# Score stacks with their rows renumbered: a restacking transfer that writes stepped partitions in place of 16 neighbours

## The chip, the cores and the metric

The kernel runs on one core of one Trainium2 chip. The metric is the device time of one launch in microseconds, lower is better. The core has five engines with queues of their own (TensorE, VectorE, ScalarE, GpSimd, called POOL in the profile, and SyncE, called SP, which here only issues transfers) and 16 DMA engines that all of them share.

## The reference, cut to what matters

Two blocks are computed on x, 16 batches of 512 tokens with 256 features, with scales, shifts and gates drawn from a condition vector:

```python
h = _layernorm(x, axis=-1) * (1 + ca) + sa
x = x + ga * _L0_attn_ref(h, W_Q, W_K, W_V, W_O)          # 16 heads of 16, rope, causal softmax over tokens
h = _layernorm(x, axis=-1) * (1 + cb) + sb
x = x + gb * _L0_ffn_ref(h, ...)
...
# _L0_ffn_ref: attention over the 16 heads of one token, then 8 gated experts
att = jnp.einsum('bthd,btgd->bthg', q, k) / np.sqrt(HD)
att = jax.nn.softmax(att, axis=-1)
out = jnp.einsum('bthg,btgd->bthd', att, v).reshape(b, t, D)
x = x + (out @ Wo + bo)
h2 = _rmsnorm(x, gamma2)
gate = jax.nn.softmax(h2 @ Wg + bg, axis=-1)
return x + jnp.einsum('btd,edf,bte->btf', h2, We, gate)
```

## The kernel before, in words

The kernel makes two passes over the 16 batches, one for each block, with a set-up ahead of each. Every pass is a software pipeline: a round of an engine holds work of several batches at once, and each engine runs through its own list of steps, tied to the others by semaphores only.

**Split numbers.** A product of float32 accuracy is made from a high and a low part of each operand: high by high, high by low, low by high. For the scores, with a depth of 16 per head, the three products are stacked along the contraction: three blocks of 16 rows (`PRODUCTS = 3`, `Q_PARTS`, `K_PARTS` name the part in each block) give the sum in one matmul. Query and key stacks are laid out by transfers, called restacking here.

**Pass one (attention over tokens).** The high and low parts lie in `e_hi`, `e_lo` with 64 partitions for a group of four heads. `restack` (line 231) writes for a group and a batch six transfers of 128 KB, each from 64 source partitions to 16 rows of `q_st` or `k_st`, rows `r * DK` to `(r + 1) * DK`. The scores (line 491, `unit_scores`) contract rows 0 to 95 (`KS_ROWS`); the transposed scores (line 504, `unit_scores_t`) contract one row more, row 96 (`M_ROW`), which holds ones in `k_st` and in `q_st` the negated maxima, brought there by a transfer of their own (`keep_max`). Before the pass, `setup_one` fills `k_st` with zeros (line 669), then row 96 with ones (line 670, a second `memset` of one partition), both on VectorE, ahead of the rest of its set-up; POOL fills `q_st` with zeros.

**Pass two (attention over the heads of a token, experts).** Tokens are taken in two halves u; half u owns rows 0 to 63 or 64 to 127 of `q_stage` and `k_stage` (`ROWS`). `restack` (line 862) brings the three blocks of 16 rows per half, 256 KB a transfer, from all 128 source partitions: six transfers for the queries, six for the keys. Rows 48 to 55 hold a pattern that masks all pairs of different tokens (`G_ROW`, written once in `setup_two`, line 1543), row 56 (`T_ROW`) the negated maxima. ScalarE copies the stages chunk by chunk into `q_fin`, `k_fin` (line 1161). The scores (line 1324) contract 56 rows of each half, the transposed scores (line 1340) 57.

The work of SyncE in a round b of pass two sets the order of the transfers on its one queue (`a_round` after line 884): store the outputs of batch b - 3; move the attention outputs of b - 1 (line 888); store `xf`; the maxima of the first half of the chunks (`maxima_in`, line 870); the twelve restacking transfers of batch b + 1 (line 862); the maxima of the second half (line 870, from `max_rows` to `q_fin`, four transfers of 4 KB); the load of `x2` (line 908); the loads of `xf` and `mod_bc` for b + 2 (lines 912, 914).

```python
if attention:
    maxima_in(b, 0)
...
    restack(b + 1, q_stage, Q_PARTS, q_p, q_hi, q_lo, q_stacked)
    restack(b + 1, k_stage, K_PARTS, k_p, k_hi, k_lo, k_stacked)
if attention:
    maxima_in(b, 1)
...
    sp.dma_start(x2[:, :, :], xf_d[bass.ds(b - 1, 1)]....)
```

Who waits for these: TensorE's `scores_t` of chunk 4 waits for the second maxima (`max_in`); VectorE's `output_step` (line 993, step 11 of 16) waits for `x2` and for TensorE's products with `wo` (line 91, `wo_done`), which wait for POOL's `o_lo`. VectorE's additions to `x2`, its copies of the outputs (line 1075) and its expert sums (line 1044) stand behind that wait, then the norm of batch b + 2 (lines 953 to 964, behind `xf` and `mod_bc`). TensorE's expert products (line 1454) wait for VectorE's and ScalarE's expert sums. In the fill of pass two (round -1) only restack, loads and norm are there.

Of the kernel before, what the change touches and what calls it, by code (L numbers as in the profile page):

```python
# [15 lines left out]
F32 = mybir.dt.float32  # L16
# [6 lines left out]
P = 128  # L23
B, S, D = 16, 512, 256
H, DK = 16, 16
# [4 lines left out]
TG = P // H  # L30
# [5 lines left out]
MASKED = -1e30  # L36
STACK = 4 * DK

KS_ROWS = 96
M_ROW = 96  # L40
Q_PARTS, K_PARTS = (0, 0, 1), (0, 1, 0)
PRODUCTS = len(Q_PARTS)
RESTACKS = 16 * 2 * PRODUCTS
# [24 lines left out]
    SUMS_AT[max(2 * _j + 1, 2)] += [_j]  # L68
    SUMS_AT[CH + 2 * _j + 1] += [NT + 2 * _j, NT + 2 * _j + 1]
ROWS = (0, P // 2)  # L70
G_ROW = PRODUCTS * DK
T_ROW = G_ROW + TG

# [63 lines left out]
def pass_one(nc, ctx, ps, ident, minus_half, x, w_q, w_k, w_v, w_o, c, wmod, ident_c, mask_c, cos_c, sin_c, x1_d,  # L139
# [22 lines left out]
    q_st, k_st = sb("q_st", [P, H, S], F32R), sb("k_st", [P, H, S], F32R)  # L162
# [60 lines left out]
    with nc.Block() as block:  # L223
        @block.sync
        def _(sp):
            def restack(b, g):

                rows, heads = slice(4 * DK * (g % 2), 4 * DK * (g % 2 + 1)), slice(4 * g, 4 * g + 4)
                for r in range(PRODUCTS):
                    for st, parts, blk in ((q_st, Q_PARTS, g // 2), (k_st, K_PARTS, ND + g // 2)):  # L230
                        sp.dma_start(st[r * DK:(r + 1) * DK, heads, :].bitcast(F32),
                                     (e_hi, e_lo)[parts[r]][rows, blk, :].bitcast(F32)).then_inc(stacked[g].sem, 16)

            def move_outputs(b, t):
# [233 lines left out]
        def _(pe):  # L468
# [13 lines left out]
            def unit_scores(b, s):  # L482
# [7 lines left out]
                for k in range(heads):  # L490
                    pe.matmul(dst[:, k * n:(k + 1) * n], q_st[0:KS_ROWS, 4 * g + h + k, qb * P:n],  # L491
                              k_st[0:KS_ROWS, 4 * g + h + k, 0:n], start=k == 0, stop=False)
                masked(dst, width, heads, qb * P, 0).then_inc(score_done.sem, 1)
# [109 lines left out]
def setup_one(nc, ps, ident, minus_half, w_q, w_k, w_v, w_o, c, wmod, ident_c, mask_c, cos_c, sin_c, mod_d, wqkv_hi,  # L603
              wqkv_lo, wout_hi, wout_lo, ident_b, mask_b, cos, sin, q_st, k_st, v_aug, room):

    with ExitStack() as ctx:
# [20 lines left out]
        with nc.Block() as block:  # L627
# [32 lines left out]
            def _(dve):  # L660
                steps = [0]

                def step(ins):

                    steps[0] += 1
                    ins.then_inc(dve_step, 1)
                    dve.wait_ge(dve_step, steps[0])

                step(dve.memset(k_st[:, :, :].bitcast(F32), 0.0))
                step(dve.memset(k_st[M_ROW:M_ROW + 1, :, :].bitcast(F32), 1.0))  # L670
                dve.wait_ge(loaded, 16 * 8)
                for ot in range(ND):
                    for t in range(ND):
# [67 lines left out]
def pass_two(nc, ctx, ps, ident, minus_half, x1_d, mod_d, xf_d, gamma1, wq, bq, wdown, bdown, wup, bup, wo, bo, gamma2,  # L741
# [110 lines left out]
    with nc.Block() as block:  # L852
        @block.sync
        def _(sp):
            def restack(b, stage, parts, src, high, low, stacked):

                for part, ready in ((0, high), (1, low)):
                    sp.wait_ge(ready.sem, ready.at(b, ND))
                    for r in [r for r in range(PRODUCTS) if parts[r] == part]:
                        for u in range(2):  # L860
                            first = ROWS[u] + r * DK
                            sp.dma_start(stage[first:first + DK, :, :].bitcast(F32),  # L862
                                         src[part][:, u, :, :].bitcast(F32)).then_inc(stacked.sem, 16)

            def maxima_in(b, h):
# [434 lines left out]
        def _(pe):  # L1300
# [12 lines left out]
            def scores(b, i):  # L1313

                pe.wait_ge(q_relaid.sem, q_relaid.at(b, i + 1))
                pe.wait_ge(k_relaid.sem, k_relaid.at(b, i + 1))
                if i == 0:
                    pe.wait_ge(exp_done.sem, exp_done.at(b - 1, 2 * CH))
                for j in range(4):
                    for u in range(2):  # L1320
                        if i and j == 0:
                            pe.wait_ge(max_done.sem, max_done.at(b, 2 * i - 1 + u))
                        rows, cols = slice(ROWS[u], ROWS[u] + T_ROW), slice(j * P, (j + 1) * P)
                        last = pe.matmul(ps[:, S_BANK + u, cols], q_fin[rows, i, cols], k_fin[rows, i, cols],  # L1324
                                         start=True, stop=True)
                        if j == 3:
                            last.then_inc(score_done.sem, 1)

            def scores_t(b, i):

                if i % 4 == 0:
                    pe.wait_ge(max_in[i // 4].sem, max_in[i // 4].at(b, 16 * 4))
                if i == 0:
                    pe.wait_ge(max_done.sem, max_done.at(b, 2 * CH))
                for j in range(4):
                    for u in range(2):
                        if i and j == 0:
                            pe.wait_ge(exp_done.sem, exp_done.at(b, 2 * i - 1 + u))
                        rows, cols = slice(ROWS[u], ROWS[u] + T_ROW + 1), slice(j * P, (j + 1) * P)
                        last = pe.matmul(ps[:, S_BANK + u, cols], k_fin[rows, i, cols], q_fin[rows, i, cols],  # L1340
                                         start=True, stop=True)
                        if j == 3:
                            last.then_inc(score_t_done.sem, 1)
# [144 lines left out]
def setup_two(nc, ctx, ident, gamma1, wq, bq, wdown, bdown, wup, bup, wo, bo, gamma2, wg, bg, we, group_c, wq_p,  # L1488
# [11 lines left out]
    with ExitStack() as sc:  # L1500
# [7 lines left out]
        with nc.Block() as block:  # L1508
            @block.sync
            def _(sp):  # L1510
# [29 lines left out]
                sp.wait_ge(pool_set, 1)  # L1540
                for n, stage in enumerate((q_stage, k_stage)):
                    for first in ROWS:
                        sp.dma_start(stage[first + G_ROW:first + G_ROW + TG, :, :].bitcast(F32),
                                     pattern[:, n, :].unsqueeze(1).broadcast_to([TG, H, S // 2])) \
                            .then_inc(placed, 16)
                sp.wait_ge(placed, 64)
# [90 lines left out]
```

## Time and profile before

| | us |
|---|---|
| median of 3 runs | 2541.84 (2539.01 to 2544.13) |
| the profiled execution | 2545.0 |
| its span | 2543.2 |
| TensorE matmuls busy | 2106.7 (83%) |
| VectorE busy | 1603.4 (63%) |
| ScalarE busy | 1104.7 (43%) |
| POOL busy | 731.7 (29%) |
| DMA queue 1 (SP and ScalarE transfers) | 196880 packets, 208.47 MB, 50.8% of 16 engines |

Pass one lasts to about 1190 us of the span, the set-up of pass two to about 1240, pass two to the end. In the profile a line number is that of the program, `PEld` is a weight load of TensorE, `SPq` the transfers that SyncE issues, an arrow `q_fin<-max_rows` names what is written and from what. The granted clock is given as a share: 1.00 is 2.4 GHz, 0.50 is 1.2 GHz.

### The profile page before, as it was taken

Reading aid. Unit: us, or ns where it says so; the run is one execution under the profiler, and the core shown is the slowest. Engines: PE = TensorE matmul, PEld = TensorE weight load, DVE = VectorE, ACT = ScalarE, POOL = GpSimd, SP = SyncE. Lnnn points to the kernel's source line nnn. Section 1 sums busy time; section 2 is a strip of 40 time slices with the busy share of each in tenths; the row PEclk is TensorE's granted clock in tenths of the full one; section 3 lists DMA queues with packets and bytes.
Section 4 is the critical chain, followed back from the end, with each engine's and each line's share of the span. In section 5 each row is a group of like instructions: output and inputs, shape, how many; then the busy total and the mean of one; then the engine's idle time right before and its main releaser. Section 6 shows DMA issues by size and latency. Waiting matters only on the chain.

```text
span 2543.2 us, 38697 instructions
## 1 busy us (share of the span) xinstructions
PE 2106.7 (83%) x14332; PEld 1439.0 (57%) x14332; DVE 1603.4 (63%) x3271; ACT 1104.7 (43%) x2194; POOL 731.7 (29%) x764
## 2 busy tenths in 40 slices
PE   3789999999999999995146888888888888888886
PEld 2556666666666666653134655665655565665664
DVE  5557777666666776664535566666766665766552
ACT  0234444444444544442124454444544444544432
POOL 2112222222222222212001144334344333434345
PEclk8789999999999999988556789999888898988997
DMA  2455555555555555552366556666446566545621
GB/s 56 59 86 89 92 92 85 94 84 87 82 78 91 86 86 91 95 86 47 86 85 93 82 97 100 96 115 90 90 93 105 84 113 115 77 93 94 95 55 36
DMA packets 206029, 219.85 MB, mean 86 GB/s; under 512 B 38969, under 2 KB 145849, under 8 KB 205841
## 3 DMA queue, kind: packets, MB, share of 16 engines
q1 hardware_dynamic: 196880, 208.47, 50.8%
q10 hardware_dynamic: 8960, 8.91, 1.3%
q8 instruction: 114, 1.87, 0.4%
q14 instruction: 75, 0.61, 0.1%
HBM read 56.25 MB, written 25.26 MB: 32 GB/s over the span
## 4 chain that ended last, share of the span: by engine, by line
PE 20%; DMA 12%; DVE 10%; SPq 3%; ACT 3%; issue 2%; POOL 1%; POOLq 0%; ACTq 0%; DVEq 0%
DMA q_fin<-max_rows 11%; PE ps L1454 9%; PE ps L91 5%; SPq L862 2%; PE ps L1324 2%; DVE xf L964 2%; PE ps L1354 2%; DVE acc L1044 1%; DVE neg_max L1052 1%; PE ps L1304 1%; PE ps L1340 1%; DMA mod_bc<-mod_scratch 1%; SPq L870 1%; DVE xf L958 1%; DVE hn L945 1%
## 5 line engine op out<-in xcount | busy, mean ns | idle before, releaser
L346 DVE TENSOR_REDUCE neg_max<-ps 128x1 f32<-128x512 f32 (+3 forms) x704 | 440.9, 631 | 329.6 <-PE ps L479 326.6
L418 ACT ACTIVATE probs<-ps 128x512 f32<-128x512 f32 (+1 forms) x704 | 387.3, 559 | 538.4 <-PE ps L479 524.1
L479 PE MATMUL ps<-mask_b,ident_b 128*128 128x128 bf16 (+2 forms) x1408 | 369.4, 262 | 0.0
L491 PE MATMUL ps<-k_st,q_st 96*128 96x512 f32 (+3 forms) x1024 | 338.8, 383 | 27.6 <-DVE neg_max L346 13.4
L504 PE MATMUL ps<-q_st,k_st 97*128 97x512 f32 (+3 forms) x1024 | 350.2, 394 | 4.1 <-DMA q_st<-neg_max_t 3.1
L1454 PE MATMUL ps<-we_hi,h_hi 128*128 128x512 f32 x512 | 243.6, 476 | 35.3 <-DVE acc L1044 35.2
L491 PEld LDWEIGHTS ps<-k_st,q_st 96*128 96x128 f32 x1024 | 183.3, 202 | 130.3 <-DVE neg_max L346 78.3
L1168 ACT ACTIVATE probs<-ps 128x512 f32<-128x512 f32 x256 | 138.8, 596 | 265.2 <-PE ps L1354 265.2
L1454 PE MATMUL ps<-we_hi,h_lo 128*128 128x512 f32 x512 | 233.1, 455 | 0.0
L479 PEld LDWEIGHTS ps<-mask_b,ident_b 128*128 128x128 bf16 x1408 | 140.8, 100 | 163.1 <-issue 101.6
L1253 POOL TENSOR_TENSOR res<-res,scaled 128x256 f32<-128x256 f32 x192 | 142.7, 743 | 312.2 <-ACT scaled L1211 302.9
L1454 PE MATMUL ps<-we_lo,h_hi 128*128 128x512 f32 x512 | 221.1, 432 | 0.0
L1052 DVE TENSOR_REDUCE neg_max<-ps 128x4 f32<-128x512 f32 x256 | 164.2, 683 | 70.1 <-PE ps L1324 70.0
L516 PE MATMUL ps<-probs,v_aug 128*32 128x512 f32 (+3 forms) x2048 | 196.3, 457 | 0.1
L504 PEld LDWEIGHTS ps<-q_st,k_st 97*128 97x128 f32 x1024 | 182.2, 203 | 11.0 <-ACT probs L418 4.9
L1340 PE MATMUL ps<-q_fin,k_fin 57*128 57x128 f32 x1024 | 111.3, 311 | 66.7 <-DMA q_fin<-max_rows 56.4
L1245 POOL TENSOR_TENSOR rstd<-ms,minus_half 128x4 f32<-128x4 f32 x48 | 51.4, 1071 | 355.4 <-DVE ms L945 223.4
L1340 PEld LDWEIGHTS ps<-q_fin,k_fin 57*128 57x128 f32 x1024 | 87.6, 207 | 110.9 <-DMA q_fin<-max_rows 59.9
L1324 PE MATMUL ps<-k_fin,q_fin 56*128 56x128 f32 x1024 | 104.6, 317 | 49.8 <-issue 25.0
L435 POOL TENSOR_TENSOR o_t<-o_t,proj 128x512 f32<-128x512 f32 x32 | 40.8, 1275 | 357.6 <-DVE proj L331 357.6
L1454 PEld LDWEIGHTS ps<-we_hi,h_hi 128*128 128x128 f32 x512 | 104.8, 205 | 65.0 <-DVE acc L1044 38.8
L1324 PEld LDWEIGHTS ps<-k_fin,q_fin 56*128 56x128 f32 x1024 | 82.7, 216 | 96.8 <-issue 88.3
(194 smaller groups left out, 4257.2 us busy)
## 6 DMA issues: line engine op xcount, KB each, us to landing
q_st<-e_hi SPq DMA_DIRECT2D x128, 128.0 KB, 4.4
k_st<-e_hi SPq DMA_DIRECT2D x128, 128.0 KB, 5.6
q_stage<-q_hi SPq DMA_DIRECT2D x64, 256.0 KB, 6.8
k_stage<-t_hi SPq DMA_DIRECT2D x64, 256.0 KB, 15.2
shared<-shared SPq DMA_DIRECT2D x128, 128.0 KB, 3.7
x_in<-in_L_attn_x_dram ACTq DMA_DIRECT2D x16, 512.0 KB, 3.9
k_st<-e_lo SPq DMA_DIRECT2D x64, 128.0 KB, 5.0
q_st<-e_lo SPq DMA_DIRECT2D x64, 128.0 KB, 5.4
```

Of the source, the lines that this page charges most:

```text
L346: dve.tensor_reduce(neg_max[:, width - 1, 4 * g + h:4 * g + h + heads], ps[:, S_BANK + s % 2, 0:heads * width * P] .rearrange("p (h n) -> ...
L418: act.activation(probs[:, first:first + heads * width * P], ps[:, ST_BANK + n % 2, 0:heads * width * P], ACT.Exp, scale=SCALE) \
L479: return pe.matmul(dst.rearrange("p (h n) -> p h n", h=heads)[:, :, first:first + P], ident_b[:, :], mask_b[:, which:which + 1, :].broadca ...
L491: pe.matmul(dst[:, k * n:(k + 1) * n], q_st[0:KS_ROWS, 4 * g + h + k, qb * P:n], k_st[0:KS_ROWS, 4 * g + h + k, 0:n], start=k == 0, stop=F ...
L504: pe.matmul(dst[:, k * cols:(k + 1) * cols], k_st[0:M_ROW + 1, 4 * g + h + k, kb * P:(kb + 1) * P], q_st[0:M_ROW + 1, 4 * g + h + k, kb * ...
L516: last = pe.matmul(ps[32 * j:32 * j + 32, PV_BANK, kb * P:S], v_aug[:, par, kb, 4 * g + j, :], probs[:, first:first + width], start=kb == ...
L1052: dve.tensor_reduce(neg_max[:, i // 4, 16 * u + 4 * (i % 4):16 * u + 4 * (i % 4) + 4], ps[:, S_BANK + u, :].rearrange("p (k n) -> p k n", ...
L1168: act.activation(probs[:, u, :], ps[:, S_BANK + u, :], ACT.Exp, scale=SCALE) \
L1253: pool.tensor_tensor(res[:, j, :], res[:, j, :], scaled[:, m % 2, :], ALU.add).then_inc(added.sem, 1)
L1324: last = pe.matmul(ps[:, S_BANK + u, cols], q_fin[rows, i, cols], k_fin[rows, i, cols], start=True, stop=True)
L1340: last = pe.matmul(ps[:, S_BANK + u, cols], k_fin[rows, i, cols], q_fin[rows, i, cols], start=True, stop=True)
L1454: last = pe.matmul(ps[:, MOE_BANK + n % 2, :], *steps[k], start=k == 0, stop=k == len(steps) - 1)
```

## The change: other rows for the same data

The three blocks of 16 rows are interleaved. In pass one depth row d of block r goes to partition 8 d + r (so a transfer writes `r:128:8`), and the maxima's row is 127. In pass two it goes to partition 4 d + r of the half (`first:last:4` over 64 rows), the pattern's eight rows to 4 k + 3, the maxima to row 35 of the half. Rows that hold no data are zero in the query stacks and one in the key stacks, so they add nothing. All 127 or 128 rows, or all 64 of a half, are contracted. `k_st` is filled with ones by one `memset`; the second goes. The transfers keep their number, their size, their sources and their place on the queue, and no wait changes.

```diff
-KS_ROWS = 96
-M_ROW = 96
+KS_ROWS = P - 1
+M_ROW = P - 1
...
-G_ROW = PRODUCTS * DK
-T_ROW = G_ROW + TG
+G_ROW = PRODUCTS
+T_ROW = G_ROW + 4 * TG
...
-                        sp.dma_start(st[r * DK:(r + 1) * DK, heads, :].bitcast(F32),
+                        sp.dma_start(st[r:P:8, heads, :].bitcast(F32),
                                      (e_hi, e_lo)[parts[r]][rows, blk, :].bitcast(F32)).then_inc(stacked[g].sem, 16)
...
-                step(dve.memset(k_st[:, :, :].bitcast(F32), 0.0))
-                step(dve.memset(k_st[M_ROW:M_ROW + 1, :, :].bitcast(F32), 1.0))
+                step(dve.memset(k_st[:, :, :].bitcast(F32), 1.0))
...
-                            first = ROWS[u] + r * DK
-                            sp.dma_start(stage[first:first + DK, :, :].bitcast(F32),
+                            first, last = ROWS[u] + r, ROWS[u] + P // 2
+                            sp.dma_start(stage[first:last:4, :, :].bitcast(F32),
                                          src[part][:, u, :, :].bitcast(F32)).then_inc(stacked.sem, 16)
...
-                        rows, cols = slice(ROWS[u], ROWS[u] + T_ROW), slice(j * P, (j + 1) * P)
+                        rows, cols = slice(ROWS[u], ROWS[u] + P // 2), slice(j * P, (j + 1) * P)
...
-                        rows, cols = slice(ROWS[u], ROWS[u] + T_ROW + 1), slice(j * P, (j + 1) * P)
+                        rows, cols = slice(ROWS[u], ROWS[u] + P // 2), slice(j * P, (j + 1) * P)
...
-                        sp.dma_start(stage[first + G_ROW:first + G_ROW + TG, :, :].bitcast(F32),
+                        sp.dma_start(stage[first + G_ROW:first + 4 * TG:4, :, :].bitcast(F32),
                                      pattern[:, n, :].unsqueeze(1).broadcast_to([TG, H, S // 2])) \
```

The one instruction that goes stands at the head of VectorE's list in the set-up of pass one (`c_e` and `c_s` are the condition's exponential and its gate, `x_res` room for a permuted weight). Before:

```order
L669 MEMSET k_st 128x8192
L670 MEMSET k_st 1x8192
L676 COPY x_res<-o_raw 128x128 x4
L678 CAST ident_b<-ident 128x128
L679 CAST mask_b<-xn 128x256
L682 TENSOR_SCALAR c_e<-c_e 128x32
```

and after the change:

```order
L669 MEMSET k_st 128x8192
L675 COPY x_res<-o_raw 128x128 x4
L677 CAST ident_b<-ident 128x128
L678 CAST mask_b<-xn 128x256
L681 TENSOR_SCALAR c_e<-c_e 128x32
```

The `memset` of one partition is gone, and the lines behind it move up by one.

## Rows read from the trace of the kernel before

**Rows 1.** The chain of waits in 1800 to 1915: start us, us, what.
```profile
1837.71 18.63 DMA q_fin<-max_rows
...
1871.16 3.61 DVE xf L964 x4
...
1913.19 18.37 DMA q_fin<-max_rows
```

**Rows 2.** Who waited for whom, whole span: us in total, times, longest us.
```profile
DVE x L993 <- DMA x<-xf_scratch: 151.2, 14, 13.1
...
PE ps L1340 <- DMA q_fin<-max_rows: 56.4, 15, 8.1
```

**Rows 3.** SyncE's timeline, 1800 to 1965: start us, us, engine, line, what.
```profile
1826.73 2.55 SPq L862 DMA_DIRECT2D q_stage<-q_hi  x4
...
1834.68 1.26 SPq L862 DMA_DIRECT2D k_stage<-t_lo  x2
1835.98 3.17 SPq L870 DMA_DIRECT2D q_fin<-max_rows  x4
1839.26 0.39 SPq L908 DMA_DIRECT2D x<-xf_scratch  x1
```

**Rows 4.** Windows; the last three numbers: granted clock, DMA share, GB/s.
```profile
1829.00:1836.00 7.00, 7.00 (x41) 5.50 (x38) 6.35 (x12) 3.11 (x6) 0.73 (x1) 1.00 1.08 119
1857.00:1860.00 3.00, 3.00 (x25) 1.82 (x24) 1.36 (x4) 0.21 (x1) 0.00 (x0) 0.50 1.09 358
132.00:136.00 4.00, 2.95 (x27) 1.47 (x26) 1.28 (x3) 1.66 (x3) 0.00 (x0) 1.00 1.07 118
1850.60:1853.00 2.40, 2.38 (x18) 2.17 (x18) 0.00 (x0) 0.00 (x0) 1.31 (x2) 1.00 1.04 119
1856.00:1861.00 5.00, 4.62 (x29) 3.19 (x30) 1.78 (x4) 1.21 (x3) 0.00 (x0) 0.50 0.95 308
1812.00:1816.00 4.00, 2.65 (x9) 2.07 (x10) 2.66 (x7) 2.96 (x7) 2.73 (x2) 0.76 0.79 157
```

**Rows 5.** TensorE's and VectorE's timelines, 1842 to 1863; idle time before, and its releaser, in brackets.
```profile
1842.82 0.88 PE L1340 MATMUL ps<-q_fin,k_fin 57*128 57x128 f32 x8
...
1846.01 0.86 PE L1340 MATMUL ps<-q_fin,k_fin 57*128 57x128 f32 x8
...
1852.70 0.28 PE L91 MATMUL ps<-wo_hi,o_lo 128*128 128x256 f32 x1
1856.38 1.11 PE L1340 MATMUL ps<-q_fin,k_fin 57*128 57x128 f32 x8 [3.40 <-DMA q_fin<-max_rows]
...
1862.24 0.28 PE L91 MATMUL ps<-wo_hi,o_lo 128*128 128x256 f32 x1
...
1857.59 1.09 DVE L993 TENSOR_TENSOR x<-ps,x 128x256 f32<-128x256 f32 x3 [10.46 <-DMA x<-xf_scratch]
```

**Rows 6.** Timelines at the start of pass two and in the fill of pass one.
```profile
1295.30 1.41 DVE L953 BATCH_NORM_STATS2 bn<-xf 128x6 f32<-128x256 f32 x4 [28.13 <-DMA mod_bc<-mod_scratch]
...
1350.05 1.12 PE L1340 MATMUL ps<-q_fin,k_fin 57*128 57x128 f32 x8 [8.09 <-DMA q_fin<-max_rows]
...
80.60 0.80 PE L491 MATMUL ps<-k_st,q_st 96*128 96x512 f32 x1 [11.43 <-DMA k_st<-e_hi]
...
153.72 0.75 DVE L305 BATCH_NORM_STATS2 bn<-x_in 128x6 f32<-128x256 f32 x2 [10.44 <-DMA x_in<-in_L_attn_x_dram]
```

**Rows 7.** Timelines of VectorE and ScalarE in the set-up of pass one.
```profile
11.16 6.88 DVE L670 MEMSET k_st<- 1x8192 f32 x1 [1.77 <-issue]
...
19.22 0.18 DVE L682 TENSOR_SCALAR c_e<-c_e 128x32 f32<-128x32 f32 x1
...
16.27 0.23 ACT L657 ACTIVATE c_e<-c_t 128x32 f32<-128x32 f32 x1 [14.25 <-DMA probs<-in_L_wmod_dram]
```

**Rows 8.** Groups by line and shape: busy us, mean ns of one, idle before.
```profile
L504 PE MATMUL ps<-q_st,k_st 97*128 97x512 f32 x256 | 132.1, 516 | 3.1 <-DMA q_st<-neg_max_t 3.1
L491 PE MATMUL ps<-k_st,q_st 96*128 96x512 f32 x256 | 126.4, 495 | 14.0 <-DMA k_st<-e_hi 11.4
```

## The prediction, as put on record before the changed kernel ran

> **What bounds the kernel now.** I read the chain of waits first, cut to one round of pass two (1837 to 1875 us, the round that I follow throughout). Its longest piece is a transfer, `q_fin<-max_rows`, 18.63 us for 16 KB; behind it TensorE takes up again, and then VectorE runs almost without a gap to its `xf` of line 964; the next such transfer begins 75.5 us after this one [rows 1]. So a round of pass two is not held by arithmetic at this place but by something in front of those 16 KB. The table of waits names the two engines that stand still for it: VectorE waits 151.2 us in 14 rounds for `x<-xf_scratch` and TensorE 56.4 us in 15 rounds for `q_fin<-max_rows` [rows 2].
>
> SyncE's own timeline says what is in front. Between 1826.73 and 1835.94 it issues the twelve restacking transfers of line 862, 256 KB each, 3.15 MB together; the maxima go out right behind them on the same queue, then the load of `x2` at 1839.26 [rows 3]. Both small waits are thus waits for the restack's bytes. The windows say how fast these move: 119 GB/s in the restack, while the DMA engines show a share of 1.08, that is, full. Some 25 us later the same engines, at a share of 1.09, move 358 GB/s, when the transfers are the 128-partition loads of `x2` and `xf` [rows 4]. In pass one the restack uses 128 KB transfers and runs at 118 GB/s [rows 4]. Twice as many transfers for the same bytes at the same rate: what is paid for is bytes, not transfers. What the slow ones share is that each writes 16 neighbouring partitions.
>
> **The change, part by part.** *The restack.* Number, size and order of transfers, their queue and their waits stay; only the partitions written move apart: 8 apart over all 128 rows in pass one, 4 apart over 64 rows in pass two. The trace holds no such transfer, so I bound its rate: from below by the present 119 GB/s (or less, see the rivals), from above by 358 GB/s. A row in between is 157 GB/s, reached by the moves of line 888, which write all 128 partitions, at a moment when SyncE issued only one 128 KB transfer per 0.9 us [rows 4]. I take 200 GB/s, above that row because there the issue and not the engines was short (share 0.79), and far below 358 because a transfer still writes only 16 rows. The twelve transfers then last 15.7 us instead of 26.4.
>
> The Trainium skill, page "SBUF — State Buffer", section "Door 1: The DMA port swizzle (why `[64,N]` ≈ `[32,N]`)", says that bits 2 to 4 and 6 of the partition number choose one of 16 ports, so that 16 neighbouring rows reach 4 of them (about 109 GB/s) and either new pattern 8 (about 218). The trace agrees for the old pattern, if a little above, with 119. By this rule of the Trainium skill the twelve would take 14.4 us, and it speaks against hoping for the 358 of a full-width load.
>
> *A steady round of pass two.* At 200 GB/s the restack ends 10.7 us earlier; the maxima and `x2` follow it. How much of that is used? TensorE ended its last product for `wo` at 1852.98 and stood until 1856.38 [rows 5]. With the maxima there, the next products start at about 1853.3 (I leave 0.3 us between the groups): 3.1 us. Next, from 1856.38 to the end of the fourth `wo` group (1862.24 + 0.28 = 1862.52) took 6.1 us, at a granted clock of 0.50, the lower of the two levels, 1.2 GHz [rows 4, 5]. Just before the stop the clock was 1.00 [rows 4]; without the stop I expect it to stay there. At full clock one step of the same kind (start of one group of line 1340 to the next) takes 1846.01 - 1842.82 = 3.2 us [rows 5], and the six `wo` products a third of the 2.4 us of the eighteen [rows 4], 0.8 us: 4.0 us, so 2.1 us more. Together 5.2 us. VectorE must follow: it started on `x2` at 1857.59 after 10.46 us of waiting [rows 5]. The first `wo` group is there at 1851.4, so it could start 6.2 us earlier, and its work up to the fourth `x2` addition then waits on TensorE as before, last on the `wo` group that ended at 1862.52; from there to 1875 the chain is VectorE's own and moves as a block [rows 1]. For `x2` to land 6.2 us earlier the restack must take 20.2 us or less, that is 156 GB/s or more: my 200 clears it, and beyond it speed buys nothing, as the `wo` products, which wait for POOL and not for a transfer, are late next. 14 rounds [rows 2] by 5.2 us: **72.8 us**. Bounds: 3.1 us if the clock is lost anyway, 6.2 us if TensorE's order costs nothing.
>
> *The start of pass two.* There the loads of the second batch stand behind the first restack, and VectorE waits 28.13 us until 1295.30 with nothing else to do; this shortens by the whole 10.7 us (bounds 0, and 16 at 300 GB/s). **10.7 us**. In the round after it TensorE waits 8.09 us for the maxima [rows 6]. The restack in front of them ends 10.7 us earlier, more than the wait is long: it goes, **8.1 us**.
>
> *Pass one.* In its steady rounds no engine waits for a restack, so the faster transfers save nothing there; what hides them is TensorE's own work, and with that gone they would be paid for. Only the fill shows them. TensorE waits 11.43 us, until 80.60, for the first six transfers, 0.79 MB: 6.6 us at 119 GB/s, 3.9 at 200, **2.7 us** less. VectorE then waits 10.44 us, until 153.72, for `x_in` [rows 6], which shares the engines with 1.57 MB of restack issued just before it; these end 5.3 us earlier, and a second restack that cuts in while `x_in` is under way is shorter too. Between 5.3 and 10.4 I take **7 us**.
>
> *The set-up.* One `memset` of a single partition goes, 6.88 us long [rows 7], since its time hangs on the row's length. Not all is won: VectorE's next chain needs ScalarE's exponential, which ends at 16.50, and it started on that at 19.22 [rows 7]: **2.7 us**.
>
> *The longer products.* Line 491 contracts 127 rows instead of 96, line 504 128 instead of 97, pass two's 64 instead of 56 and 57. No instruction is added. A product of 97 rows and 512 columns reads 516 ns, one of 96 rows 495 [rows 8]; they stand behind different neighbours, so I take nothing and keep 21 ns by 1024 products, 22 us, for the range. The added rows hold ones against zeros, and cost no instruction to fill.
>
> **Sum.** 72.8 + 10.7 + 8.1 + 2.7 + 7 + 2.7 = 104.0 us. The profiled execution took 2545.0 us, 3.2 above the median of the runs shown, 2541.84; from the median the same saving gives **2438 us**.
>
> **The rivals.** *Nothing changes but the set-up.* The restack would be held by a cost of each transfer, or on the side that is read. The Trainium skill ("SBUF — State Buffer", section "The DMA setup-cost knee") puts some 2 us on every transfer whatever its size; twelve in a row would come close to the 26.4 us seen. As a mechanism of this kernel: if each transfer had to end before the next, twelve of 26.4 / 12 = 2.2 us would be left as they are by the change. Against it: 128 KB and 256 KB transfers show the same rate, and the engines are full [rows 4]. A limit on the read side is harder to exclude, as the sources do not move. Time: only the memset's 2.7 us, 2539 us. Chance 0.06.
>
> *Slower: rows that are not neighbours cost more.* If a stepped destination is cut into smaller or slower writes, every restack grows. Place: again the queue in front of the maxima and `x2`. It decides as soon as the rate falls below 119 GB/s. At 10% less the twelve take 29.3 us, 2.9 more, in 16 rounds of pass two: +47 us, less the 2.7, about 2586 us. For it: no transfer of the trace with 16 stepped rows. Against it: each row written still gets long contiguous runs, and 128 rows at once run three times as fast [rows 4]. Chance 0.07.
>
> *Partly.* The clock falls although TensorE no longer stops, or the longer products cost their 22 us: 14 by 3.1 + 10.7 + 8.1 + 2.7 + 5.3 + 2.7 = 73 us saved, 2469 us, or 82 saved, 2460. Still faster; both lie in my range.
>
> **How the numbers follow.** The forecast, in its full or partial form, 0.87; no change 0.06; slower 0.07. What a measurement of this kernel can tell from no change is about 0.2%, 5 us; the 2.7 us of the set-up lie within. The range's low end is 14 by 6.2 + 16 + 8.1 + 2.7 + 10.4 + 2.7 = 127 us saved, 2415 us. Its high end takes the partial case with half of the products' cost and the lower ends at the fill: 43 + 8 + 8 + 2.7 + 5 + 2.7 - 11 = 58 saved, 2483 us. Outside lie the two rivals and little else.
>
> **What would show it.** Right: a window inside the restack at 180 to 240 GB/s with the engines still full; the two waits of [rows 2] gone or below 10 us for TensorE and near 60 us for VectorE (now mostly for `wo`); rounds of pass two 70 us apart instead of 75.5; a clock of 1.00 where [rows 4] has 0.50; line 491 unchanged in mean. Wrong: the restack still at 119 GB/s (the no-change rival), below it (the slower one), or the waits gone and the rounds still 75 us apart, which would mean that VectorE's chain, not the transfers, sets the round.

## The result and the profile after

The changed kernel takes 2414.81 us (median of 4 runs, 2409.24 to 2421.93) against 2540.66 us before (4 runs, 2539.01 to 2544.13): a ratio of 0.9504, 95% interval 0.9482 to 0.9527. It saves 126 us where the forecast was 104; the time lies at the very low end of the range, 0.2 us outside it. The profiled execution of the changed kernel took 2421.93 us, its span is 2420.1 us, 123.1 less than before, and TensorE's mean granted clock rose from 0.878 to 0.906. (Below line 670 the changed file has one line less, so L993, L1340 and L862 of before are L992, L1339 and L861 of after.)

First the windows of the changed kernel: two inside restacks (pass one, pass two), then the products behind the maxima in the followed round (they answer to the windows with clock 0.50 of [rows 4]), then a stretch behind another stop at the end of the round before it, then a stretch of pass one a little over one round long. The columns after the width are the busy times of PE, PEld, DVE, ACT and POOL, then the granted clock, the DMA engines' share and GB/s.

```profile
68.00:72.00 4.00, 0.00 (x0) 0.00 (x0) 0.00 (x0) 0.00 (x0) 0.00 (x0) 0.50 0.88 246
1808.00:1816.00 8.00, 8.00 (x45) 6.09 (x44) 7.33 (x12) 4.99 (x10) 1.47 (x2) 1.00 1.07 234
1830.40:1835.00 4.60, 4.60 (x46) 3.44 (x46) 2.71 (x8) 2.12 (x4) 0.00 (x0) 1.00 0.00 0
1790.60:1797.40 6.80, 6.80 (x27) 5.49 (x26) 4.37 (x8) 3.28 (x7) 1.61 (x2) 0.51 0.49 122
600.00:676.00 76.00, 71.23 (x533) 46.57 (x531) 56.42 (x117) 38.00 (x73) 17.68 (x16) 1.00 0.39 100
```

The restack moves 234 to 246 GB/s where it moved 118 and 119 [rows 4], with the engines as full as before (1.07 in pass two). The Trainium skill ("SBUF — State Buffer", "Door 1: The DMA port swizzle") has 8 ports carry about 218 GB/s and 4 about 109; the trace agrees with the factor of two and lies some 10% above either figure. The products behind the maxima now run at a granted clock of 1.00, the level of 2.4 GHz (1830.40 to 1835.00). But a stretch at half clock follows elsewhere in the round (1790.60), and pass one shows 1.00 from 600 to 676 us, where the kernel before shows this:

```profile
600.00:676.00 76.00, 72.40 (x521) 47.39 (x520) 54.35 (x104) 37.57 (x73) 16.61 (x15) 0.96 0.49 79
```

The table of waits of the changed kernel, the lines that answer to [rows 2, 6] (engine, line, releaser: us in total, times, longest):

```profile
DVE x L992 <- PE ps L91: 85.7, 49, 6.3
DVE bn L952 <- DMA mod_bc<-mod_scratch: 20.0, 2, 15.1
PE ps L1339 <- ACT probs L1167: 11.0, 27, 0.9
DVE bn L305 <- DMA x_in<-in_L_attn_x_dram: 8.4, 2, 7.8
PE ps L491 <- DMA k_st<-e_hi: 8.3, 1, 8.3
```

Neither wait of [rows 2] is left. VectorE's `x` now waits for the `wo` products, as forecast (85.7 us, where the forecast had near 60); TensorE does not wait for the maxima at all. The wait of 28.13 us for `mod_bc` is down to 15.1, that of 11.43 for the first restack to 8.3. The chain of waits of the changed kernel through the same round (start, us, what) shows that no transfer is in it any more; the 18.63 us of [rows 1] are replaced by TensorE's own products:

```profile
1825.50 1.14 PE ps L1453 x4
1826.64 1.37 issue
1828.01 2.37 PE ps L91 x18
1830.38 0.59 PE ps L1339 x7
1830.97 0.67 PE ps L1453 x2
...
1834.29 0.41 DVE x L992
```

From the first `wo` group to the end of the fourth took 11.92 us before (1850.60 to 1862.52) and takes 6.03 now (1828.01 to the end of the last `wo` product, 1833.76 + 0.28). That is 5.9 us, more than the 5.2 that the forecast took for a round.

Where the 123.1 us lie is read from the issue times of the `x_in` load (one in each round of pass one), the first `mod_bc` and the first `q_stage` transfer of each round of pass two, in both traces:

| stretch | before | after | saved | forecast |
|---|---|---|---|---|
| set-up, to the first `x_in` | 37.3 | 34.7 | 2.6 | 2.7 |
| fill of pass one, to the fifth `x_in` | 248.5 | 230.1 | 18.4 | 9.7 |
| eleven steady rounds of pass one | 749.7 | 728.1 | 21.6 | 0 |
| end of pass one, to the first `mod_bc` | 205.0 | 200.6 | 4.4 | 0 |
| fill of pass two, to the fourth restack | 140.6 | 120.4 | 20.2 | 18.8 |
| thirteen steady rounds of pass two | 971.5 | 917.0 | 54.5 | 72.8 (14 rounds) |
| drain | 190.6 | 189.3 | 1.3 | 0 |

So two things are to be explained: 21.6 us in a place where nothing was expected (with 4.4 and part of the 18.4 beside it), and 4.2 us a round of pass two, where 5.9 us are seen to be won at the place itself. The profiled execution is the slowest of the four; in the profiles of two kernels below with the same pass two (old and long products over rows 4 apart in pass one) its 13 rounds take 910 us, which is 4.7 us a round.

### The profile page after: what moved, and what is told of

It reads as the page before. It is cut to its first block and busy times, and to the rows that moved or that the text cites. A ratio compares the mean times of both kernels' runs of the same rounds, so it can differ in the third digit from the quotient of the medians.

```text
span 2420.1 us, 38696 instructions
## 1 busy us (share of the span) xinstructions
PE 2064.9 (85%) x14332; PEld 1406.7 (58%) x14332; DVE 1599.2 (66%) x3270; ACT 1105.4 (46%) x2194; POOL 733.3 (30%) x764
## 5 line engine op out<-in xcount | busy, mean ns | idle before, releaser
L479 PE MATMUL ps<-mask_b,ident_b 128*128 128x128 bf16 (+2 forms) x1408 | 362.3, 257 | 0.0
L504 PE MATMUL ps<-q_st,k_st 128*128 128x512 f32 (+3 forms) x1024 | 342.1, 385 | 3.8 <-DMA q_st<-neg_max_t 2.8
L491 PE MATMUL ps<-k_st,q_st 127*128 127x512 f32 (+3 forms) x1024 | 331.5, 376 | 15.2 <-DMA k_st<-e_hi 8.3
L491 PEld LDWEIGHTS ps<-k_st,q_st 127*128 127x128 f32 x1024 | 177.8, 196 | 115.4 <-DVE neg_max L346 72.1
L1453 PE MATMUL ps<-we_hi,h_lo 128*128 128x512 f32 x512 | 227.7, 445 | 0.0
L504 PEld LDWEIGHTS ps<-q_st,k_st 128*128 128x128 f32 x1024 | 178.5, 199 | 9.9 <-ACT probs L418 4.9
L1323 PE MATMUL ps<-k_fin,q_fin 64*128 64x128 f32 x1024 | 109.3, 330 | 35.9 <-DVE neg_max L1051 23.6
L1323 PEld LDWEIGHTS ps<-k_fin,q_fin 64*128 64x128 f32 x1024 | 87.1, 227 | 86.7 <-issue 78.9
L1353 PE MATMUL ps<-probs,v_aug 128*32 128x128 f32 x2048 | 92.6, 297 | 44.9 <-ACT probs L1167 44.0
L449 POOL TENSOR_TENSOR qk_rot<-rot_a,rot_b 128x512 f32<-128x512 f32 x64 | 82.0, 1282 | 158.8 <-DVE rot_b L297 158.8
```

Of the source, the lines that this page charges most:

```text
L479: return pe.matmul(dst.rearrange("p (h n) -> p h n", h=heads)[:, :, first:first + P], ident_b[:, :], mask_b[:, which:which + 1, :].broadca ...
L504: pe.matmul(dst[:, k * cols:(k + 1) * cols], k_st[0:M_ROW + 1, 4 * g + h + k, kb * P:(kb + 1) * P], q_st[0:M_ROW + 1, 4 * g + h + k, kb * ...
L1453: last = pe.matmul(ps[:, MOE_BANK + n % 2, :], *steps[k], start=k == 0, stop=k == len(steps) - 1)
```

## The experiments

All of them are compared with the kernel before on the same chip. Three theories stood for pass one: **A**, the longer products keep TensorE's clock; **B**, the faster transfers shorten the rounds; **C**, a mere shift in time does. The prediction's own view (longer products cost up to 22 us or nothing) was the rival.

**Longer products without faster transfers.** Products as long as in the change in both passes, and the restack as before. Against the kernel before:

```
-KS_ROWS = 96
-M_ROW = 96
+KS_ROWS = P - 1
+M_ROW = P - 1
...
-                        rows, cols = slice(ROWS[u], ROWS[u] + T_ROW), slice(j * P, (j + 1) * P)
+                        rows, cols = slice(ROWS[u], ROWS[u] + P // 2), slice(j * P, (j + 1) * P)
```

(and the same in the transposed scores, and the single memset).

> The kernel before with the products longer as in the change (127 and 128 rows in pass one, 64 in pass two) and the single memset, but with the restack still on 16 neighbouring rows. It tells where the 21.6 us come from that the eleven steady rounds of pass one lost with the change (749.7 to 728.1 us), which the prediction put at nothing. Theory A: the longer products let TensorE keep its clock in pass one (granted clock 0.96 before, 1.00 after in 600 to 676 us). Then this kernel gains about 21.6 + 2.6 = 24 us: 2516 us, with rounds of pass one of 65.6 to 67.0 us. Theory B: the faster transfers do it. Then only the memset is left: 2538 us, rounds of 68.3 us, restack at 119 GB/s in both passes. Rival from the prediction: longer products cost 21 ns each, up to 22 us: 2560 us.

Measured: 2510.36 us (4 runs, 2506.62 to 2515.29), ratio 0.9889 [0.9859, 0.9919]. The restack is as slow as before, and yet 29 us are saved. Theory B falls. In its profiled execution the rounds of pass one are mixed: 68.3 us in three of the eleven, 65.6 to 67.4 in the others (before: 68.2 to 68.4 in ten, the first 67.0). Rounds of pass two stay at 74.5 to 75.3 us but for the first and one other, so what the change wins there is not won by its longer products.

**The single memset alone.**

```
-                step(dve.memset(k_st[:, :, :].bitcast(F32), 0.0))
-                step(dve.memset(k_st[M_ROW:M_ROW + 1, :, :].bitcast(F32), 1.0))
+                step(dve.memset(k_st[:, :, :].bitcast(F32), 1.0))
```

> The kernel before with the one memset of ones in place of the two, nothing else. Prediction's term for the set-up: 2.7 us, 2538 us, rounds of pass one unchanged at 68.3 us. Theory C, that any shift of the rounds in time moves where TensorE's clock falls and so gives the shorter rounds of pass one: 2538 - 22 = 2516 us.

Measured: 2534.75 us (10 runs, 2526.96 to 2545.46), ratio 0.9989 [0.9972, 1.0007]: not to be told from no change, and in line with a term of 2.7 us. Theory C is not all wrong: in its profiled execution the first rounds of pass one are 65.7 to 67.0 us long and then, from 542 us on, all 68.3, so some rounds are short without any longer product. But 2526.96, the fastest of its ten runs, is slower than the slowest of the run above.

**The changed kernel with the old products in pass one.** Fast transfers over 64 rows, contraction as before:

```
-KS_ROWS = P - 1
-M_ROW = P - 1
+KS_ROWS = 96
+M_ROW = 96
...
-                        sp.dma_start(st[r:P:8, heads, :].bitcast(F32),
+                        sp.dma_start(st[r:64:4, heads, :].bitcast(F32),
```

> The changed kernel, but in pass one the restack writes rows 4 apart over 64 rows, and the products contract 96 and 97 rows as before. Theory A (longer products keep the clock): pass one gives back its 21.6 us, 2437 us, rounds of 68.3 us. Theory B (faster transfers): 2415 us as with the change, restack near 246 GB/s, steady rounds of pass one of 65.6 to 67.0 us.

Measured: 2444.11 us (4 runs, 2436.47 to 2447.43), ratio 0.9623 [0.9592, 0.9654]. The eleven rounds take 749.9 us, as long as before the change, although the restack is as fast as with it. The profile shows why. In both kernels TensorE stands for 2 us in each round ahead of the first product for `wout`. The changed kernel with the old products (timeline of TensorE, then the windows of the stop and of what follows it):

```profile
801.62 0.64 PE L516 MATMUL ps<-probs,v_aug 128*32 128x256 f32 x8
804.24 0.55 PE L91 MATMUL ps<-wout_hi,o_hi 128*128 128x256 f32 x1 [1.98 <-issue]
```

```profile
802.40:803.60 1.20, 0.00 (x0) 0.00 (x0) 0.00 (x0) 0.93 (x2) 1.20 (x2) 1.00 0.62 201
803.80:810.40 6.60, 6.16 (x30) 4.78 (x31) 1.44 (x3) 0.60 (x1) 1.07 (x2) 0.50 0.26 87
```

And the same place of the changed kernel:

```profile
785.14 0.64 PE L516 MATMUL ps<-probs,v_aug 128*32 128x256 f32 x8
787.79 0.35 PE L91 MATMUL ps<-wout_hi,o_hi 128*128 128x256 f32 x1 [2.01 <-issue]
```

```profile
785.00:787.80 2.80, 0.79 (x11) 0.27 (x10) 0.45 (x1) 1.60 (x3) 2.69 (x3) 1.00 0.67 211
787.80:794.60 6.80, 6.80 (x54) 5.49 (x54) 3.72 (x8) 1.83 (x4) 2.20 (x3) 1.00 0.23 71
```

The stop is as long in both (1.98 and 2.01 us). Behind it the clock is granted at 0.50, the level of 1.2 GHz, in the one and at 1.00 in the other, and the same first product reads 0.55 us against 0.35.

One stop of each kernel does not settle it, for the clock falls behind this stop in the changed kernel too, and stays behind it in a kernel with the old products too. First a round of the changed kernel (its stop ends at 720.79), then two rounds of the kernel with the memset alone (stops that end at 336.09 and 601.68):

```profile
720.80:727.60 6.80, 6.80 (x45) 5.50 (x45) 3.15 (x7) 1.52 (x3) 1.42 (x2) 0.75 0.24 73
```

```profile
336.10:342.70 6.60, 6.60 (x54) 5.38 (x54) 3.50 (x8) 1.80 (x3) 2.20 (x3) 1.00 1.09 116
601.50:608.10 6.60, 6.42 (x31) 5.04 (x32) 1.70 (x4) 0.85 (x2) 0.81 (x2) 0.50 1.08 112
```

Over the eleven rounds, in every kernel measured here, those without a stretch at half clock take 65.6 to 66.0 us, those with 3.4 us of it 66.9 to 67.5, and those with 6.8 us of it 68.2 to 68.4. What the products' length goes with is how many rounds are of the last kind. With the old products these are ten of the eleven in the kernel before, ten in this one, eleven in the kernel with pass two alone changed, seven in the one with the memset alone. With the longer ones they are none in the changed kernel (four rounds with 3.4 us, seven with none), three in the run with the longer products alone, and none or one in every other run below with the longer products.

**The changed kernel with rows 4 apart in pass one, but the long products.** Against the run before this one only `KS_ROWS = M_ROW = P - 1`.

> The run before with rows 4 apart over 64 in pass one gave 2444 us with products of 96 and 97 rows; this one has the same transfers and products of 127 and 128 rows as the change has. If the length of the products alone keeps the clock: 2415 us, rounds of pass one of 65.6 to 67.0 us. If rows 8 apart over 128 were what did it: 2444 us and rounds of 68.3 us.

Measured: 2414.17 us (4 runs, 2410.77 to 2422.40), ratio 0.9494 [0.9470, 0.9519], the same as the change; the eleven rounds take 728.1 us (264.49 to 992.54). The eleven rounds with the old products, then with the long ones:

```profile
268.53:1018.40 749.87, 708.73 (x5017) 467.33 (x5016) 525.68 (x1013) 356.85 (x683) 182.82 (x165) 0.95 0.33 88
```

```profile
264.49:992.54 728.05, 686.76 (x5017) 449.90 (x5016) 524.58 (x1013) 356.75 (x683) 183.14 (x165) 0.99 0.34 91
```

The other engines' work is the same, the granted clock is 0.95 and 0.99. The two runs differ in nothing but the products' length (and, with `M_ROW`, the row that the maxima go to): 30 us. Theory A holds, in the sense that the clock is kept in more of the rounds, not in all.

**The stop filled, nothing else changed.** If the clock is what the rounds of pass one lose, filling the stop must give the gain without any longer product. In the kernel before:

```
+                        if j == 0 and inputs:
+                            pe.wait_ge(e_lo_done.sem, e_lo_done.at(b + 1, NT - 1))
+                            for _ in range(12):
+                                pe.matmul(ps[:, A_BANK, 0:D], wout_hi[:, 0, 0:P], wout_hi[:, 0, :],
+                                          start=True, stop=True)
                         if j == 0:
                             pe.wait_ge(o_hi_done.sem, o_hi_done.at(b - 1, ND))
```

> The kernel before, with twelve products of 256 columns in each round of pass one, whose results are overwritten, put into the 2 us for which TensorE stands still ahead of the first product for wout. Theory: the shorter rounds of pass one come from TensorE's clock alone, which falls to 0.50 behind this stop and costs a round of 68.3 us in place of 65.6 to 67.0. Then the clock stays and pass one gains its 15 to 22 us without any change of the transfers: about 2517 us, rounds of 65.6 us. Rival: the clock is not what the rounds wait for, or falls at another stop: 2540 us or slower by up to 16 rounds of 1.4 us, 2562 us.

Measured: 2514.75 us (4 runs, 2510.53 to 2515.25), ratio 0.9881 [0.9860, 0.9901]. Its eleven rounds of pass one are 65.7 to 66.0 us. TensorE's timeline of this kernel across the place where the stop was, and three windows, the last over its eleven rounds:

```profile
801.04 0.64 PE L516 MATMUL ps<-probs,v_aug 128*32 128x256 f32 x8
801.61 1.69 PE L592 MATMUL ps<-wout_hi 128*128 128x256 f32 x12
803.71 0.36 PE L91 MATMUL ps<-wout_hi,o_hi 128*128 128x256 f32 x1 [0.41 <-issue]
```

```profile
600.00:676.00 76.00, 73.58 (x546) 49.04 (x546) 53.24 (x103) 36.17 (x69) 21.15 (x19) 1.00 0.63 95
803.00:811.00 8.00, 7.59 (x60) 5.95 (x58) 4.18 (x9) 2.29 (x4) 2.81 (x4) 1.00 1.07 115
284.09:1007.60 723.51, 700.58 (x5149) 463.08 (x5148) 525.13 (x1013) 356.93 (x682) 183.18 (x165) 1.00 0.57 91
```

Work whose result is thrown away makes the kernel 29 us faster. All that the edit adds is products and a wait, and neither can shorten a round by itself; what goes with the gain is the granted clock, 1.00 over all eleven rounds. The Trainium skill ("TensorE: Matmul & The Clock Gate", "HAM oscillation — how this bites in real kernels") tells of this pattern, a wait in each tile that drops the clock and is paid each time; the trace agrees, with 68.3 us a round against 65.7. The wait in the page's example is a longer one, for a transfer; here the stops are of 1.8 to 2.0 us.

**Each pass alone.** The change's lines of pass one in the kernel before, and those of pass two in another; of each the transfer:

```
-                        sp.dma_start(st[r * DK:(r + 1) * DK, heads, :].bitcast(F32),
+                        sp.dma_start(st[r:P:8, heads, :].bitcast(F32),
```

```
-                            first = ROWS[u] + r * DK
-                            sp.dma_start(stage[first:first + DK, :, :].bitcast(F32),
+                            first, last = ROWS[u] + r, ROWS[u] + P // 2
+                            sp.dma_start(stage[first:last:4, :, :].bitcast(F32),
```

> The change in pass one alone (rows 8 apart, longer products there, the single memset); pass two as before. By the sum of the stages that were read from the two traces: 2.6 (set-up) + 18.4 (fill of pass one) + 21.6 (steady rounds of pass one) + some 2 to 4.5 (end of pass one) = 45 to 47 us saved, 2494 us, and pass two keeps its rounds of 75.1 us and the wait of 28 us for mod_bc. By the prediction's terms alone (2.7 + 2.7 + 7): 2528 us.

> The change in pass two alone (rows 4 apart over 64, products over 64 rows); pass one and its two memsets as before. If the two passes add up, what the change saves in all (2539.6 to 2414.8) less what pass one alone saved (44.8) is left: 80 us, 2460 us, with rounds of pass two of 71.6 us and rounds of pass one of 68.3 us. By the prediction's terms for pass two (72.8 + 10.7 + 8.1 = 91.6 us): 2448 us.

Measured: pass one alone 2494.8 us (4 runs, 2493.34 to 2495.90), ratio 0.9826 [0.9800, 0.9853]; pass two alone 2458.88 us (4 runs, 2451.24 to 2459.99), ratio 0.9659 [0.9638, 0.9680]. The product of the two ratios is 0.949, the change's own is 0.9504: the passes add up. In the first, pass two's steady rounds stay at 74.5 to 75.4 us but for the first one; in the second, pass one's stay at 68.2 to 68.4. The forecast's terms gave 12 us for the first and 92 for the second; 45 and 85 were measured.

**Rows closer together.** The changed kernel with rows 2 apart over 32 rows in pass two and 3 apart over 48 in pass one:

```
...
-                        sp.dma_start(st[r:P:8, heads, :].bitcast(F32),
+                        sp.dma_start(st[r:48:3, heads, :].bitcast(F32),
...
-                            first, last = ROWS[u] + r, ROWS[u] + P // 2
-                            sp.dma_start(stage[first:last:4, :, :].bitcast(F32),
+                            first = ROWS[u] + P // 4 * (r // 2) + r % 2
+                            sp.dma_start(stage[first:first + P // 4:2, :, :].bitcast(F32),
...
```

(and the rows of the pattern and the maxima to fit).

> The changed kernel with the written rows closer together: 2 apart over 32 rows in pass two, 3 apart over 48 rows in pass one; the products are as long as in the change. Theory of ports (16 rows that reach 8 ports where neighbours reach 4): in pass two the same rate as with rows 4 apart, 234 to 250 GB/s, rounds of 71.6 us; in pass one the 48 rows of three transfers fall 8, 8, 8, 8, 4, 4, 4, 4 on the ports where the change has 6 on each, so some three quarters of its rate, 185 GB/s. Rival (what counts is how far apart the rows are): at half the distance half of the gain in rate is lost, some 180 GB/s in pass two, and the fill's waits for mod_bc and maxima grow by 3 to 5 us each. Time by either: 2415 to 2425 us, as beyond 156 GB/s the rate should buy nothing in the steady rounds.

Measured: 2423.7 us (4 runs, 2419.68 to 2426.94), ratio 0.9526 [0.9507, 0.9546]. Its windows, two in the restack of pass one and one in that of pass two:

```profile
70.00:74.00 4.00, 0.00 (x0) 0.00 (x0) 0.00 (x0) 0.00 (x0) 0.00 (x0) 0.50 1.02 168
72.00:75.00 3.00, 0.00 (x0) 0.00 (x0) 0.00 (x0) 0.00 (x0) 0.00 (x0) 0.50 1.09 137
1820.00:1828.00 8.00, 8.00 (x45) 6.06 (x45) 7.21 (x12) 4.99 (x10) 1.47 (x2) 1.00 1.07 222
```

Half the distance costs 5% of the rate in pass two (222 against 234 GB/s), so distance is not what counts. Rows 3 apart lie farther from each other than rows 2 apart and are slower, 137 to 168 GB/s. That order is what the port rule of the Trainium skill cited above gives: of the sixteen rows of one such transfer three fall on the fullest port, where the change has two. Two thirds of 246 are 164, an estimate for a transfer held by its fullest port. The 185 expected took the three products' rows together, and missed; a transfer seems to be held by its own fullest port, which no other run tests. The price shows in the fill: the fifth `x_in` at 271.6 us, not 264.8.

**A rate in between.** The changed kernel, in pass two one of the three products' rows neighbouring again:

```
-G_ROW = PRODUCTS
-T_ROW = G_ROW + 4 * TG
+G_ROW = PRODUCTS * DK
+T_ROW = G_ROW + TG
...
+                            first, gap = ROWS[u] + (r, r, 2 * DK)[r], (2, 2, 1)[r]
+                            sp.dma_start(stage[first:first + gap * DK:gap, :, :].bitcast(F32),
...
```

(and the transfer of the pattern to fit).

> The changed kernel, but in pass two only two of the three products' rows are spread (2 apart over 32 rows); the third writes 16 neighbouring rows. Eight transfers at 223 to 234 GB/s and four at 119: 9.2 + 8.8 = 18.0 us for the twelve, 175 GB/s, some 4.7 us longer than with the change. Theory of the prediction: beyond 156 GB/s (20.2 us) the rate buys nothing in a steady round. Then rounds of pass two stay at 71.6 and 68.5 us, and only the fill of pass two pays, 4 to 8 us: 2420 us. Rival: the rounds follow the restack all the way: 13 rounds by up to 4.7 us more, 2480 us.

Measured: 2419.53 us (4 runs, 2417.37 to 2423.19), ratio 0.9518 [0.9503, 0.9532]. Three of its windows, each of 1 us: one in the spread rows, one in the neighbouring ones, and the first one in which the loads of `x2` show their own rate:

```profile
1809.00:1810.00 1.00, 1.00 (x7) 0.82 (x5) 0.94 (x2) 0.18 (x1) 0.00 (x0) 1.00 1.09 248
...
1820.00:1821.00 1.00, 1.00 (x12) 0.56 (x14) 0.96 (x3) 0.00 (x0) 0.00 (x0) 1.00 1.05 105
...
1827.00:1828.00 1.00, 1.00 (x19) 0.56 (x18) 0.00 (x0) 0.00 (x0) 0.93 (x2) 1.00 1.10 302
```

The twelve transfers were issued from 1806.51 on, so the queue is through after some 20.5 us, where 18.0 were expected, against 16 in the changed kernel; and the rounds are still 71.6 and 68.5 us apart. These 20.5 us are 153 GB/s on average, close to the forecast's bound of 156, so beyond it the rate bought nothing in a steady round.

**The stops of pass two, filled.** The changed kernel still has two stops in a round of pass two, of 3.5 us (ahead of the last values of a batch, for ScalarE's probabilities) and of 2.1 us (ahead of an expert's product, for VectorE). Products whose results are overwritten go into the first, the second, and both:

```
+                for _ in range(26 if i == CH - 1 else 0):
+                    pe.matmul(ps[:, PV_BANK, 2 * P:4 * P], wo_p[0][:, 0, 0:P], wo_p[0][:, 0, :], start=True, stop=True)
                 for u in range(2):
...
                         scores(b, i)
+                        if s == 2 and first:
+                            pe.wait_ge(v_kept.sem, v_kept.at(b, 4))
+                            for _ in range(14):
+                                pe.matmul(ps[:, A_BANK + 2, 0:D], wo_p[0][:, 0, 0:P], wo_p[0][:, 0, :],
+                                          start=True, stop=True)
```

> The changed kernel with 26 products of 256 columns, whose results are overwritten, put into the 3.5 us for which TensorE stands at the end of each round of pass two, waiting for ScalarE's probabilities. Theory: rounds of 71.6 us are those in which the clock is 0.50 for 6.8 us behind both stops of the round (this one and the 2.1 us before the experts' products), and rounds of 68.5 us those with less of it; the prediction's 5.2 us a round were too much by what the clock gives back there. Then without this stop the rounds are 68.5 us or shorter: 13 by 2.5 to 3.2 us, 2380 us. Rival: VectorE's chain sets the round and the low clock lies beside it: 2415 us and 71.6 us.

> The same for the other stop: the changed kernel with 14 products of 256 columns in the 2.1 us ahead of the experts' products of a round. Theory: the clock stays at 1.00 there, rounds of 68.5 us or shorter, 2380 us. Rival: VectorE sets the round there: 2415 us, or slower by up to 16 rounds of 1 us, 2431 us, if the products hold up what follows.

> Both stops of pass two filled. Theory: all of the low clock that is left in a round goes (2 by 6.8 us at half speed, up to 6.8 us a round as TensorE counts it, less where VectorE is next): rounds of 65 to 68 us, 2350 to 2380 us. Rival: another engine holds the round at 71.6 us: 2415 us.

Measured: the first 2385.53 us (4 runs, 2381.91 to 2390.83), ratio 0.9384 [0.9369, 0.9399], rounds of 66.1 to 67.9 us; the second 2382.51 us (4 runs, 2381.63 to 2387.51), ratio 0.9369 [0.9354, 0.9385], rounds of 67.9 to 69.0; both 2366.55 us (4 runs, 2366.06 to 2368.08), ratio 0.9309 [0.9295, 0.9323], rounds of 66.0 to 66.3. Of the kernel with both, TensorE's timeline at the first stop and a window over one and a half rounds; then the window of one round of the changed kernel:

```profile
1748.77 2.20 PE L1350 MATMUL ps<-wo_hi 128*128 128x256 f32 x17
1751.41 0.92 PE L1355 MATMUL ps<-probs,v_aug 128*32 128x128 f32 x16 [0.44 <-ACT probs L1167]
```

```profile
1740.00:1840.00 100.00, 95.23 (x721) 70.28 (x720) 77.38 (x172) 57.27 (x121) 47.25 (x54) 1.00 0.39 95
```

```profile
1733.00:1804.20 71.20, 63.25 (x438) 44.47 (x437) 49.43 (x108) 36.30 (x75) 28.51 (x32) 0.90 0.42 103
```

The granted clock of a round goes from 0.90 to 1.00, and rounds of 71.6 and 68.5 us become 66.0. So the clock, not VectorE's chain, held the rounds of 71.6 us. This last kernel is 176 us faster than the kernel before on the same chip (2543.0), and some 48 us faster than the changed one (a ratio of 0.9309 against 0.9504).

## Where the prediction was right, and where it failed

*The transfers.* Right: neighbouring rows were the limit. The rate taken, 200 GB/s, was low; 234 and 246 were measured. In the steady rounds that is worth nothing, as the run with 20.5 us for the twelve shows.

*A steady round of pass two.* The mechanism was right and its size off: 5.2 us forecast, 4.2 measured (54.5 in 13 rounds; 4.7 in two other executions). At the place itself 5.9 us are won, the wait is gone and the clock is 1.00 there. Some of it is given back later: the stretch at half clock behind the 2.1 us stop lasts 6.8 us after the change (1790.60 to 1797.40), while in the round of the kernel before it ended within 3.5 us of its start (1888.7 to 1892). The forecast followed the clock at one stop and took it for unchanged at the others. That the clock behind the other two stops sets what is left is shown by the three fillings.

*The fill of pass two* was forecast at 18.8 and measured at 20.2: the wait for `mod_bc` shrank by 13.0 instead of 10.7, because the rate was higher.

*Pass one, steady rounds.* That the faster transfers save nothing there was right: with the old products these rounds last 749.9 us whether the restack is fast or slow. The step that failed is **the longer products**. The forecast took nothing for them and kept 22 us of cost for the range; they saved 29 us, which is why the time lies below the forecast. No product takes longer. Line 491 and line 504 read, by form:

```profile
L504 PE MATMUL ps<-q_st,k_st 128*128 128x512 f32 x256 | 125.4, 490 | 2.8 <-DMA q_st<-neg_max_t 2.8
L491 PE MATMUL ps<-k_st,q_st 127*128 127x512 f32 x256 | 124.6, 488 | 11.0 <-DMA k_st<-e_hi 8.3 <-DVE neg_max L346 0.9
```

against 516 and 495 ns [rows 8]; part of that is the clock, but at a clock of 1.00 too the timelines show 0.48 us for 97x512 in the kernel with the old products and 0.47 to 0.48 for 128x512 now. And they gained: without them the changed kernel is 29.3 us slower (2444.11 against 2414.81; 21.8 of it in the steady rounds, 4.4 at the end of pass one and 4.0 in the fill, by the stages of the two traces). The term had the wrong sign. The trace of the kernel before held the hint: a granted clock of 0.96 in the middle of pass one, which was not followed to the stop behind which it fell.

*The fill of pass one* was forecast at 9.7 and measured at 18.4. Of this 4.0 belong to the longer products. The rest, 14.4, is put down to the transfers, though this stretch also differs by some 5 us between launches (243.9 us in the kernel with the memset alone, 248.5 in the kernel before): the first restack's wait gave 3.1 (2.7 forecast), the `x_in` wait of 10.44 us is down to 0.7, so 9.8 (7 forecast). The 1.5 us that remain were not separated further.

*The set-up*: 2.7 forecast, 2.6 read.

*The rivals.* No change, and slower by stepped rows, are excluded by the rate. The case that the clock falls although TensorE no longer stops at the maxima holds in part, at another stop.

Without the longer products of pass one the saving would have been 126 - 29 = 97 us, near the 104: the forecast of the rest was 7 us too high, that of the products 29 too low. That 97 is so near is in part luck: in the profile without them the 13 rounds of pass two save 61 us, 12 less than forecast, and the two fills save 35, 6 more.

What stays open is why, with products that contract more rows, fewer rounds lose the clock behind a stop of the same length. The runs show that it is so, with next to nothing else changed, and that neither kind of product decides it at a single stop. Nor is it shown why the rounds of the kernel before fall into 68.3 us and stay there once they have.

## What to carry to other kernels

A transfer's rate depends on which rows it touches: spread a 16-row transfer before shortening it, and measure the rate in a window inside it with the engines full. Read TensorE's granted clock behind every regular stop, in every stage, before pricing a change as free. Stops of 2 to 3.5 us cost here about as much again through the clock (2.7 us a round in pass one for one of 2 us, 5.6 in the longer rounds of pass two for 5.6 us of stops), and throw-away products in them paid at once. Look at all rounds before reading a cause off one stop.

## What was not expected of the hardware

- Contracting 127 and 128 rows in place of 96 and 97 took no more time for a product, and the granted clock over eleven rounds, each with a 2 us stop, was 0.99 in place of 0.95: 30 us in all (2444.11 and 2414.17 us).
- Filling stops with products whose results are overwritten gained 29 us in the kernel before and 48 us in the changed one.
- Sixteen rows 2 apart were written at 222 GB/s, 4 apart at 234, 3 apart at 137 to 168, side by side at 119.
